# Attention projection on one core: the rotated weights' high and low parts share one stationary tile, and the next chunk's layer-norm statistics are computed ahead of the rotation

## The chip, the cores and the metric

The kernel runs on one core of one Trainium2 chip. The metric is the device time of one execution in microseconds (us). The kernel before took 3239.81 us in the median of three runs (3238.47 to 3241.17).

## What is computed

One transformer block on x of shape 8 x 1024 x 512, in float32. The change lies in the attention's input projection, which is, for each token:

```python
x = layernorm(x)
ct_q = x @ Wd_q + bd_q;   query = ct_q @ Wu_q + bu_q + rope(ct_q @ Wq_r + bq_r)
ct_kv = x @ Wd_kv + bd_kv; key = ct_kv @ Wu_k + bu_k + rope(x @ Wk_r + bk_r)
value = ct_kv @ Wu_v + bu_v
```

Scores, softmax and the output of 16 heads of 32 features follow, then the output projection, a second layer norm and a gated feed-forward layer. `rope` turns pairs of features by an angle that depends on position and feature. With the reference's formula all angles but those of the first 32 features vanish in float32, so that only these 32 features of query and key (64 rows in all) are rotated; for the other 480 the rotated weights are simply added to the plain ones.

## The kernel before

The program has four stages, one after the other: `fold_block` multiplies the down and up weights into one weight each, `project_block` projects, `attend_block` is attention, `mix_block` is everything behind it. The change touches the first two.

**Precision.** Products are made in a float32 format of reduced precision (F32R). So a weight W is kept as W_hi, its rounded value, and W_lo, the rest, and an activation likewise; a product is W_hi x_hi + W_hi x_lo + W_lo x_hi, three matrix products. `fold_block` makes the parts: ScalarE copies the high part (lines 148 to 155), VectorE subtracts it (lines 177, 178, 186, 187, 191). The weights of the 64 rotated rows have tiles of their own, `rot_hi` and `rot_lo`, 128 x 4 x 128 each. Columns 0 to 31 hold the query's rows, 32 to 63 the key's, and columns 64 to 127 are set to zero (line 163).

**The projection** works through 16 chunks of 512 tokens (8 batches, 2 chunks each; batch 0 and batch 7 are written out, the six between are a loop on each engine). `x_in` has two buffers by parity. Each engine has its own program, and they meet through semaphores:

- TensorE, per chunk (`body`, from the rotation on): `rotated` makes 12 products (4 blocks of 128 features, three products each; lines 422 to 424 in `features`) into `ps_r`. Then come 12 items of 12 products: six plain query and key groups, the two groups that hold rotated rows (`q0`, `k0`), four value tiles. Each item takes one of four PSUM banks `ps_p`, and waits for the item four before it to have been read. After item 3 and after item 5 stand two blocks of transposes each (`TURNS`, line 415, eight matmuls of 128 columns) of the next chunk's normalised `x_in`.
- ScalarE: `rot` (line 498) copies rows 0 to 63 of `ps_r` with a bias into `y_rot`; `high` makes the high part of each plain item; `x_hi` the high part of the turned input.
- VectorE: waits for `y_rot`, swaps neighbouring rows (`stream_shuffle`, line 644) into `y_swap`; then `norm` for the next chunk: four `bn_stats` (line 573), four `bn_aggr` (578), variance plus epsilon (581), a wait for `rstd_done`, and four `tensor_scalar` that normalise `x_in` in place (584). Then, in the items' order, the low parts (597), the low parts of the turned input (590), the sums of the rotated groups (607), the value tiles (621).
- GpSimd: waits for the swap, multiplies `y_rot` by cos (548) and `y_swap` by sin (549), adds them in two halves into `y_sum` (555), and only then raises the next chunk's variance to the power -1/2 (`inv_std`, 538).
- The DMA queue of SyncE loads the next-but-one chunk's `x_in` as soon as its buffer has been turned, and stores the high and low parts to DRAM.

The last chunk (15) is different: no next chunk is normalised, and between its products stand the first score products of attention (`max_product`, line 264), whose maxima VectorE reduces (280). One of the four banks that these use is that of `ps_r`, so TensorE first waits for `rot_y` there.

```python
rotated(c, par, lambda: None)
if final:
    pe.wait_ge(rot_y, c + 1)
```

Of the kernel before, what the change touches and what calls it, by code (L numbers as in the profile page):

```python
# [19 lines left out]
F32 = mybir.dt.float32  # L20
F32R = mybir.dt.float32r
# [21 lines left out]
def is_first(c):  # L43

    return type(c) is int and c == 0


def fold_block(nc, sem, t, w, att, drams, load_x):
# [3 lines left out]
    with ExitStack() as ctx:  # L52
# [87 lines left out]
        @block.scalar  # L140
        def _(act):
            for i in range(3 * FC):
                kind, c = divmod(i, FC)
                act.wait_ge(product, i + 1)
                if i == FC:
                    act.wait_ge(loaded[1], n_loads[1])
                if kind == 0:
                    nc.scalar.copy(w["q_hi"][:, c, :], ps_a[i % 2][:, :])
                    nc.scalar.copy(w["rot_hi"][:, c, 0:HD], ps_y[i % 2][:, 0:HD]).then_inc(hi_done, 1)
                elif kind == 1:  # L150
                    act.wait_ge(k_sum, c + 1)
                    nc.scalar.copy(w["k_hi"][:, c, :], k_full[:, c % 2, :])
                    nc.scalar.copy(w["rot_hi"][:, c, HD:2 * HD], wkr[:, c, 0:HD]).then_inc(hi_done, 1)
                else:
                    nc.scalar.copy(w["v_hi"][:, c, :], ps_a[i % 2][:, :]).then_inc(hi_done, 1)

        @block.vector
        def _(dve):

            nc.vector.memset(att["k"][0][ROWS:ROWS + 1, :, :].bitcast(F32), 1.0)  # L160
            nc.vector.memset(att["ones"][:], 1.0).then_inc(att["ones_done"], 1)
            for part in ("rot_hi", "rot_lo"):
                nc.vector.memset(w[part][:, :, 2 * HD:P].bitcast(F32), 0.0)
            nc.vector.memset(bd_cols[:], 1.0).then_inc(bias_sb, 1)
            for i in range(3 * FC):
                kind, c = divmod(i, FC)
                if i == FC:
                    dve.wait_ge(loaded[1], n_loads[1])
                    dve.wait_ge(bias_sb, 1)
                    for j in range(LC):  # L170
                        nc.vector.tensor_scalar(bd_cols[:, j, :], bd_cols[:, j, :], bdkv[:, j:j + 1], None,
                                                ALU.mult).then_inc(bcols, 1)
                a, y = ps_a[i % 2], ps_y[i % 2]
                dve.wait_ge(product, i + 1)
                if kind == 0:
                    dve.wait_ge(hi_done, i + 1)
                    nc.vector.tensor_tensor(w["q_lo"][:, c, :], a[:, :], w["q_hi"][:, c, :], ALU.subtract)
                    nc.vector.tensor_tensor(w["rot_lo"][:, c, 0:HD], y[:, 0:HD], w["rot_hi"][:, c, 0:HD],
                                            ALU.subtract).then_inc(lo_done, 1)
                elif kind == 1:  # L180
                    kf = k_full[:, c % 2, :]
                    nc.vector.tensor_copy(kf[:, 0:HD], a[:, 0:HD])
                    nc.vector.tensor_tensor(kf[:, HD:D], a[:, HD:D], wkr[:, c, HD:D], ALU.add).then_inc(k_sum, 1)
                    dve.wait_ge(k_sum, c + 1)
                    dve.wait_ge(hi_done, i + 1)
                    nc.vector.tensor_tensor(w["k_lo"][:, c, :], kf, w["k_hi"][:, c, :], ALU.subtract)
                    nc.vector.tensor_tensor(w["rot_lo"][:, c, HD:2 * HD], wkr[:, c, 0:HD], w["rot_hi"][:, c, HD:2 * HD],
                                            ALU.subtract).then_inc(lo_done, 1)
                else:
                    dve.wait_ge(hi_done, i + 1)  # L190
                    nc.vector.tensor_tensor(w["v_lo"][:, c, :], a[:, :], w["v_hi"][:, c, :], ALU.subtract).then_inc(lo_done, 1)
            dve.wait_ge(bias_ps, 1)
            rot_q, rot_k = bd_cols[:, 0, 0:FC], bkr
            nc.vector.tensor_tensor(t["bq"][:, :], ps_b[:, 0:FC], buq[:, :], ALU.add)
            nc.vector.tensor_tensor(rot_q, ps_b[:, FC:2 * FC], bqr[:, :], ALU.add)
            nc.vector.tensor_tensor(t["bk"][:, :], ps_b[:, 2 * FC:3 * FC], buk[:, :], ALU.add)
            nc.vector.tensor_tensor(t["bv"][:, :], ps_v[:, :], buv[:, :], ALU.add).then_inc(bias_sb, 1)
            dve.wait_ge(bias_sb, 2)
            for total, rot, row in ((t["bq"], rot_q, 0), (t["bk"], rot_k, HD)):
                nc.vector.tensor_copy(t["br"][row:row + HD, :], rot[0:HD, 0:1])  # L200
                for q in range(HD, P, HD):
                    nc.vector.tensor_tensor(total[q:q + HD, 0:1], total[q:q + HD, 0:1], rot[q:q + HD, 0:1], ALU.add)
                nc.vector.tensor_tensor(total[:, 1:FC], total[:, 1:FC], rot[:, 1:FC], ALU.add)
# [90 lines left out]
def project_block(nc, sem, held, t, w, x_v, x_in, x_loaded, att, grouped, scratch):  # L294
# [18 lines left out]
    with ExitStack() as ctx:  # L313
# [32 lines left out]
        half_set = sem("half_set")  # L346
        rot_zero = sem("rot_zero")
        rot_y = sem("rot_y")
        rot_swap = sem("rot_swap")
        rot_mul = sem("rot_mul")  # L350
        rot_sum = sem("rot_sum")
# [54 lines left out]
        def _(pe):  # L406
# [19 lines left out]
                        between()  # L426
                return m

            def rotated(c, par, between):
                if not is_first(c):  # L430
                    pe.wait_ge(rot_y, c)
                features(ps_r[:, :], par, "rot", slice(0, P), between).then_inc(rot_proj, 1)

            def item(c, par, n, between):
                kind, g = ITEMS[n]
# [21 lines left out]
            def body(i, last):  # L457
                for par in range(CPB):
                    c = i * CPB + par
                    pe.wait_ge(xlo_done, c * FC + FC)  # L460
                    final = last and par == CPB - 1
                    todo = list(range(STEPS - 1)) if final else []

                    def maxima(count):
                        for _ in range(count if todo else 0):
                            max_product(nc, pe, att, ps_m, t["ident"], 0, 0, 1, todo.pop(0))

                    rotated(c, par, lambda: None)
                    if final:
                        pe.wait_ge(rot_y, c + 1)  # L470
                    for n in range(NI):
                        item(c, par, n, lambda: maxima(1))
                        maxima(AFTER[n])
                        if not final:
                            for f in TURNS.get(n, ()):
                                transpose(c + 1, 1 - par, f)
# [55 lines left out]
        def _(pool):  # L532
# [3 lines left out]
            def inv_std(c):  # L536
                pool.wait_ge(ln_step, c * 3 + 3)
                nc.gpsimd.tensor_tensor(rstd[:, :], rstd[:, :], minus_half[:, :], ALU.pow).then_inc(rstd_done, 1)
# [4 lines left out]
            def body(i, last):  # L543
                for par in range(CPB):
                    c = i * CPB + par
                    cs = slice(par * CH, (par + 1) * CH)
                    pool.wait_ge(rot_swap, c + 1)
                    nc.gpsimd.tensor_tensor(y_cos[:, :], y_rot[:, :], t["cos"][:, cs], ALU.mult)  # L548
                    nc.gpsimd.tensor_tensor(y_swap[:, :], y_swap[:, :], t["sin"][:, cs], ALU.mult).then_inc(rot_mul, 1)
# [3 lines left out]
                    for k in range(2):  # L553
# [1 line left out]
                        p_ = nc.gpsimd.tensor_tensor(y_sum[0:HD, k, :], y_cos[rows, :], y_swap[rows, :], ALU.add)  # L555
                        p_.then_inc(rot_sum, 1)
                        pool.wait_ge(rot_sum, c * 2 + k + 1)
                    if not (last and par == CPB - 1):
                        inv_std(c + 1)

            inv_std(0)
            body(0, False)
# [3 lines left out]

        @block.vector
        def _(dve):
            def norm(c, par, loads):
                dve.wait_ge(x_loaded[par], 16 * loads)  # L570
                x = x_in[par]
                for s in range(TPC):
# [6 lines left out]
                v.then_inc(ln_step, 1)  # L579
                dve.wait_ge(ln_step, c * 3 + 2)  # L580
                nc.vector.tensor_scalar(rstd[:, :], mv[:, :, 1], EPS, None, ALU.add).then_inc(ln_step, 1)
                dve.wait_ge(rstd_done, c + 1)
                for s in range(TPC):
                    v = nc.vector.tensor_scalar(x[:, s, :], x[:, s, :], mv[:, s, 0:1], rstd[:, s:s + 1],
# [51 lines left out]
            def body(i, last):  # L636
                for par in range(CPB):
                    c = i * CPB + par
                    more = not (last and par == CPB - 1)
                    dve.wait_ge(rot_y, c + 1)  # L640
                    if not is_first(c):
                        dve.wait_ge(rot_sum, c * 2)
                    dve.sem_inc(held, 1)
                    nc.vector.stream_shuffle(y_swap[:, :], y_rot[:, :], SWAP).then_inc(rot_swap, 1)  # L644
                    if more:
                        norm(c + 1, 1 - par, i + 1 + par)
                    if last and par == CPB - 1:

                        for n in range(NI):
# [12 lines left out]
                        for f in TURNS.get(n, ()):  # L662
                            x_lo(c + 1, 1 - par, f)

            norm(0, 0, 1)
            for f in range(FC):
                x_lo(0, 0, f)
            body(0, False)
# [727 lines left out]
def block_program(nc, x, wdqT, bdq, wuq, buq, wqr, bqr, wkr, bkr, wdkvT, bdkv, wuk, buk, wuv, buv, wo, bo,  # L1396
# [10 lines left out]
    with ExitStack() as ctx:  # L1407
# [29 lines left out]
        with ExitStack() as early:  # L1437
            def sb(name, shape, dt=F32):
# [5 lines left out]
            t["bk"] = sb("bk", [P, FC])  # L1444
            t["br"] = sb("br", [2 * HD, 1])
            t["bv"] = sb("bv", [P, D])
            w = {k: sb("w_" + k, [P, FC, D if len(k) == 4 else P], F32R)
                 for k in ("q_hi", "q_lo", "k_hi", "k_lo", "v_hi", "v_lo", "rot_hi", "rot_lo")}
            x_in = [sb(f"x_in{i}", [P, TPC, D]) for i in range(CPB)]
            x_loaded = [sem(f"x_loaded{i}") for i in range(CPB)]  # L1450
            x_v = x.rearrange("b (h s p) d -> b h p s d", h=CPB, p=P)
# [57 lines left out]
```

## Time and profile before

| | |
|---|---|
| median of three runs | 3239.81 us |
| profiled execution | 3239.41 us |
| its span (first to last instruction) | 3237.6 us |
| mean granted TensorE clock | 0.981 |
| TensorE matmul busy, share of the span | 3097.1 us, 96% |
| VectorE busy | 2201.2 us, 68% |
| GpSimd busy | 2034.4 us, 63% |
| ScalarE busy | 1487.9 us, 46% |

The span is that of one profiled execution; 1.8 us of its time lie outside of it. The busy shares are means over stages with different limits, so they say little about one stage. A matmul's time in the records is longer than the interval to the next one, since matmuls overlap in the array: what one costs in a full stream is the distance between two starts. Times in the rows are microseconds from the span's start unless marked ns; PE is TensorE, PEld its weight loads, DVE VectorE, ACT ScalarE, POOL GpSimd.

### The profile page before, as it was taken

What the parts mean: (1) busy time and instruction counts of PE and PEld (TensorE: products, weight loads), DVE (VectorE), ACT (ScalarE), POOL (GpSimd) and SP (SyncE); (2) the same over time, 40 slices, a digit from 0 to 9 for tenths busy, and PEclk for the clock granted to TensorE, in tenths of its full rate; (3) what the DMA queues carried; (4) which work ended last, traced back from release to release, by engine and by line L of the source; (5) the groups of instructions that cost most, each with busy time, mean ns of one, the idle gap of its engine ahead of it and who ended that gap; (6) DMA issues with size and microseconds to landing.
All of it is one profiled execution on the core that took longest, in us unless ns stands there. A gap on an engine that the chain in (4) does not pass through costs nothing. (4 is left out here: it accounts for less than half of the span.)

```text
span 3237.6 us, 43860 instructions
## 1 busy us (share of the span) xinstructions
PE 3097.1 (96%) x16020; PEld 2049.8 (63%) x16020; DVE 2201.2 (68%) x3337; ACT 1487.9 (46%) x2714; POOL 2034.4 (63%) x654
## 2 busy tenths in 40 slices
PE   7999999989999999999999999999975999999998
PEld 4888888855555555555555555555524778777876
DVE  3555445567777777777777777777718777887784
ACT  1222122226666666666666666666652232233232
POOL 0111112127888888888888888888874566666663
PEclk8999999989999999999999999999987999999999
DMA  3454544652424242424242423333115133233221
GB/s 102 157 188 162 175 167 164 188 144 56 102 57 102 57 102 57 102 57 102 61 100 63 96 68 90 74 85 78 35 49 147 53 105 104 61 95 104 83 73 40
DMA packets 179855, 315.79 MB, mean 98 GB/s; under 512 B 16081, under 2 KB 52081, under 8 KB 179697
## 3 DMA queue, kind: packets, MB, share of 16 engines
q1 hardware_dynamic: 179696, 313.70, 35.1%
q8 instruction: 97, 1.59, 0.2%
q14 instruction: 62, 0.50, 0.1%
HBM read 194.59 MB, written 118.49 MB: 97 GB/s over the span
## 5 line engine op out<-in xcount | busy, mean ns | idle before, releaser
L280 DVE TENSOR_REDUCE part_max<-ps_m 128x1 f32<-128x512 f32 x1984 | 1211.8, 681 | 415.3 <-PE ps_m L264 415.3
L911 POOL TENSOR_TENSOR pairs<-probs 128x2048 f32<-128x2048 f32 x256 | 1169.3, 4577 | 307.3 <-ACT probs L892 302.2
L892 ACT ACTIVATE probs<-ps_s 128x512 f32<-128x512 f32 x2048 | 1036.8, 624 | 429.4 <-PE ps_s L804 357.9
L264 PE MATMUL ps_m<-k_stack,q_stack 96*128 96x512 f32 x1984 | 817.2, 413 | 40.3 <-DVE neg_max L277 34.2
L804 PE MATMUL ps_s<-q_stack,k_stack 97*128 97x512 f32 x2048 | 818.3, 402 | 6.2 <-PEq L313 4.1
L264 PEld LDWEIGHTS ps_m<-k_stack,q_stack 96*128 96x128 f32 x1984 | 377.1, 190 | 307.8 <-DVE part_max L280 136.0
L817 PE MATMUL ps_o<-probs,v_tiles 128*32 128x512 f32 x4096 | 494.8, 601 | 0.0
L804 PEld LDWEIGHTS ps_s<-q_stack,k_stack 97*128 97x128 f32 x2048 | 387.9, 190 | 136.7 <-ACT probs L892 21.7
L548 POOL TENSOR_TENSOR y_cos<-y_rot,cos 64x512 f32<-64x512 f32 x16 | 20.5, 1283 | 475.6 <-DVE y_swap L644 475.6
L915 POOL TENSOR_TENSOR pairs<-pairs 128x2048 f32<-128x2048 f32 x64 | 293.1, 4579 | 5.0
L817 PEld LDWEIGHTS ps_o<-probs,v_tiles 128*32 128x32 f32 x4096 | 107.3, 109 | 233.6 <-issue 177.0
L1274 POOL TENSOR_TENSOR gate<-gate,xs 128x512 f32<-128x512 f32 x64 | 115.2, 1802 | 131.3 <-DVE diff L1340 113.8
L828 PE MATMUL ps_s<-pairs,ones 128*32 128x512 f32 x1536 | 176.7, 592 | 1.3 <-POOL pairs L911 1.3
L1194 ACT ACTIVATE relu<-mix_p 128x512 f32<-128x512 f32 x64 | 38.3, 598 | 240.9 <-PE mix_p L1092 186.0
L1358 DVE TENSOR_TENSOR ka_lo<-relu,ka_hi 128x512 fp32r<-128x512 f32 x64 | 112.8, 1762 | 47.8 <-ACT ka_hi L1188 45.5
L1090 PE MATMUL mix_p<-mix_w_o_hi,o_hi 128*128 128x512 f32 x256 | 103.5, 404 | 42.3 <-DVE o_lo L1384 26.8
L1243 POOL TENSOR_TENSOR xs<-mix_x_in,bo 128x512 f32<-128x512 f32 x64 | 115.0, 1801 | 25.9 <-DMA mix_x_in<-in_x 21.5
L828 PEld LDWEIGHTS ps_s<-pairs,ones 128*32 128x32 f32 x1536 | 49.8, 110 | 116.6 <-issue 113.1
L621 DVE TENSOR_TENSOR st_v<-ps_p,bv 128x512 f32<-128x512 f32 x64 | 44.2, 690 | 98.1 <-PE ps_p L450 98.1
L1090 PE MATMUL mix_p<-mix_w_v_hi,ka_hi 128*128 128x512 f32 x256 | 102.6, 401 | 8.4 <-DVE ka_lo L1358 8.3
L1332 DVE SCALAR_TENSOR_TENSOR mixed<-diff,mu_k,xT 128x512 f32<-128x512 f32 x64 | 109.3, 1747 | 0.6
L1261 POOL TENSOR_TENSOR relu<-relu 128x512 f32<-128x512 f32 x64 | 68.8, 1085 | 64.1 <-ACT relu L1194 64.1
(178 smaller groups left out, 4748.8 us busy)
## 6 DMA issues: line engine op xcount, KB each, us to landing
q_stack<-q_hi_scratch SPq DMA_DIRECT2D x128, 256.0 KB, 5.8
k_stack<-k_hi_scratch SPq DMA_DIRECT2D x64, 512.0 KB, 10.3
x_in<-in_x SPq DMA_DIRECT2D x16, 1024.0 KB, 5.5
q_hi_scratch<-st_hi SPq DMA_DIRECT2D x64, 256.0 KB, 2.3
q_lo_scratch<-st_lo SPq DMA_DIRECT2D x64, 256.0 KB, 2.5
k_hi_scratch<-st_hi SPq DMA_DIRECT2D x64, 256.0 KB, 2.4
k_lo_scratch<-st_lo SPq DMA_DIRECT2D x64, 256.0 KB, 2.7
v_scratch<-st_v SPq DMA_DIRECT2D x64, 256.0 KB, 2.3
```

Of the source, the lines that this page charges most:

```text
L264: nc.tensor.matmul(bank[:, :], att["q"][r][0:ROWS, half, h, q * P:(q + 1) * P], att["k"][r][0:ROWS, h, kc * CH:(kc + 1) * CH], start=True, ...
L280: nc.vector.reduce_max(part_max[:, half, j, kc:kc + 1], bank[:, :], AX).then_inc(att["m_read"], 1)
L804: nc.tensor.matmul(ps_s[v % SR][:, :], ks[r][:, a, kt * P:(kt + 1) * P], qs[r][:, qc, a, :], start=True, stop=True).then_inc(scored, 1)
L817: m = nc.tensor.matmul(ps_o[a * HD:(a + 1) * HD, :], vt[r][:, kt, a * HD:(a + 1) * HD], probs[:, (r * UNITS + u) % PR, k, a, :], start=kt ...
L828: m = nc.tensor.matmul(ps_s[v % SR][a * HD:(a + 1) * HD, :], ones[:, :], pairs[:, w, a, :], start=k == 0, stop=k == SUMS - 1)
L892: nc.scalar.activation(probs[:, (r * UNITS + u) % PR, x // HG, x % HG, :], ps_s[place(u * UT + x) % SR][:, :], ACT.Exp, scale=SCALE).then_ ...
L911: nc.gpsimd.tensor_tensor(pairs[:, w, :, :], probs[:, (r * UNITS + u) % PR, 0, :, :], probs[:, (r * UNITS + u) % PR, 1, :, :], ALU.add).th ...
L915: nc.gpsimd.tensor_tensor(pairs[:, 1, :, :], pairs[:, 0, :, :], pairs[:, 1, :, :], ALU.add).then_inc(pair_done, 1)
L1090: nc.tensor.matmul(out, stat_hi(f), mov_hi(f), start=f == 0, stop=False)
L1243: nc.gpsimd.tensor_tensor(xs[par][:, s, :], x_in[:, s, :], bo[:, :], ALU.add).then_inc(xb_done, 1)
L1274: nc.gpsimd.tensor_tensor(gate[:, s, :], gate[:, s, :], xs[par][:, s, :], ALU.add).then_inc(out_done, 1)
L1358: nc.vector.tensor_tensor(ka_lo[:, g, :], relu[:, g % RELU, :], ka_hi[:, g, :], ALU.subtract).then_inc(kal_done, 1)
```

## The change

One tile `rot` takes the place of `rot_hi` and `rot_lo`. Its columns 0 to 63 hold the high parts of the 64 rotated rows, its columns 64 to 127 their low parts; nothing is zeroed any more. `rotated` makes two products for each of the 4 feature blocks, the tile with x_hi and with x_lo: rows 0 to 63 of `ps_r` then hold the high weights' sum, rows 64 to 127 the low weights' (the product W_lo x_lo, left out before, is now in it). ScalarE copies rows 0 to 63 as before, and VectorE adds rows 64 to 127 to `y_rot`, with a new semaphore `rot_full`, for which TensorE waits where it waited for `rot_y`. `norm` is split: `statistics` (lines 573 to 581) stands ahead of VectorE's wait for the rotation, `normalise` (584) behind the swap as before. On GpSimd `inv_std` of the next chunk stands ahead of the rotation's products.

```diff
-            for part in ("rot_hi", "rot_lo"):
-                nc.vector.memset(w[part][:, :, 2 * HD:P].bitcast(F32), 0.0)
...
-                    nc.vector.tensor_tensor(w["rot_lo"][:, c, 0:HD], y[:, 0:HD], w["rot_hi"][:, c, 0:HD],
+                    nc.vector.tensor_tensor(w["rot"][:, c, 2 * HD:3 * HD], y[:, 0:HD], w["rot"][:, c, 0:HD],
...
-            def rotated(c, par, between):
+            def rotated(c, par):
+
                 if not is_first(c):
-                    pe.wait_ge(rot_y, c)
-                features(ps_r[:, :], par, "rot", slice(0, P), between).then_inc(rot_proj, 1)
+                    pe.wait_ge(rot_full, c)
+                for f in range(FC):
+                    nc.tensor.matmul(ps_r[:, :], w["rot"][:, f, :], xT_hi[par][:, f, :], start=f == 0, stop=False)
+                    m = nc.tensor.matmul(ps_r[:, :], w["rot"][:, f, :], xT_lo[par][:, f, :], start=False, stop=f == FC - 1)
+                m.then_inc(rot_proj, 1)
...
                     if final:
-                        pe.wait_ge(rot_y, c + 1)
+                        pe.wait_ge(rot_full, c + 1)
...
+                    if not (last and par == CPB - 1):
+                        inv_std(c + 1)
                     pool.wait_ge(rot_swap, c + 1)
                     nc.gpsimd.tensor_tensor(y_cos[:, :], y_rot[:, :], t["cos"][:, cs], ALU.mult)
...
-                    if not (last and par == CPB - 1):
-                        inv_std(c + 1)
...
+                    if more:
+                        statistics(c + 1, 1 - par, i + 1 + par)
                     dve.wait_ge(rot_y, c + 1)
+                    nc.vector.tensor_tensor(y_rot[:, :], ps_r[2 * HD:P, :], y_rot[:, :], ALU.add).then_inc(rot_full, 1)
                     if not is_first(c):
                         dve.wait_ge(rot_sum, c * 2)
+                    dve.wait_ge(rot_full, c + 1)
                     dve.sem_inc(held, 1)
                     nc.vector.stream_shuffle(y_swap[:, :], y_rot[:, :], SWAP).then_inc(rot_swap, 1)
                     if more:
-                        norm(c + 1, 1 - par, i + 1 + par)
+                        normalise(c + 1, 1 - par)
```

## Rows read from the trace of the kernel before

**Rows 1.** Windows, chunks 1 to 14: busy PE, PEld, DVE, ACT, POOL; clock; DMA share, GB/s.

```profile
109.57:629.67 520.10, 520.10 (x2410) 433.24 (x2410) 260.80 (x462) 111.77 (x182) 85.41 (x70) 1.00 0.52 175
```

**Rows 2.** Timeline of TensorE, chunk 4: start, duration, instruction.

```profile
258.20 0.39 PE L422 MATMUL ps_rotated<-xT_hi,w_rot_hi 128*128 128x512 f32 x1
...
260.92 0.39 PE L422 MATMUL ps_p<-xT_hi,w_q_hi 128*128 128x512 f32 x1
...
271.81 1.03 PE L415 MATMUL ps_turned<-ident,x_in 128*128 128x128 f32 x8
272.60 0.48 PE L422 MATMUL ps_p<-xT_hi,w_k_hi 128*128 128x512 f32 x1
```

**Rows 3.** Timeline of VectorE, the same chunk; in brackets idle time and its releaser.

```profile
258.40 0.69 DVE L621 TENSOR_TENSOR st_v<-ps_p,bv 128x512 f32<-128x512 f32 x1 [2.03 <-PE ps_p L450]
...
262.08 0.73 DVE L644 STREAM_SHUFFLE y_swap<-y_rot 64x512 f32<-64x512 f32 x1
262.70 2.45 DVE L573 BATCH_NORM_STATS2 ln_stats<-x_in 128x6 f32<-128x512 f32 x4
265.30 0.38 DVE L578 BATCH_NORM_AGGREGATE ln_mv<-ln_stats 128x2 f32<-128x6 f32 x4
265.71 1.18 DVE L581 TENSOR_SCALAR ln_rstd<-ln_mv 128x4 f32<-128x4 f32 x1
269.43 1.92 DVE L584 TENSOR_SCALAR x_in<-x_in,ln_mv,ln_rstd 128x512 f32<-128x512 f32 x4 [2.53 <-POOL ln_rstd L538]
271.25 2.07 DVE L597 SCALAR_TENSOR_TENSOR st_lo<-ps_p,bq,st_hi 128x512 fp32r<-128x512 f32 x3
...
282.11 0.75 DVE L607 SCALAR_TENSOR_TENSOR group<-ps_p,bq,y_sum 128x512 f32<-128x512 f32 x1 [1.11 <-PE ps_p L424]
```

**Rows 4.** Timeline of ScalarE, the same chunk.

```profile
261.12 0.68 ACT L498 ACTIVATE y_rot<-ps_rotated,br 64x512 f32<-64x512 f32 x1 [12.02 <-PE ps_rotated L424]
```

**Rows 5.** Timeline of GpSimd, the same chunk.

```profile
262.88 1.28 POOL L548 TENSOR_TENSOR y_cos<-y_rot,cos 64x512 f32<-64x512 f32 x1 [30.64 <-DVE y_swap L644]
264.13 1.29 POOL L549 TENSOR_TENSOR y_swap<-y_swap,sin 64x512 f32<-64x512 f32 x1
265.58 2.63 POOL L555 TENSOR_TENSOR y_sum<-y_cos,y_swap 32x512 f32<-32x512 f32 x2 [0.16 <-POOL y_swap L549]
268.38 1.01 POOL L538 TENSOR_TENSOR ln_rstd<-ln_rstd,ln_minus_half 128x4 f32<-128x4 f32 x1 [0.17 <-POOL y_sum L555]
```

**Rows 6.** Groups by line, up to 560 us: busy us, mean ns of one.

```profile
L590 DVE TENSOR_TENSOR xT_lo<-ps_turned,xT_hi 128x512 fp32r<-128x512 f32 x56 | 36.0, 680 | 3.1 <-ACT xT_hi L492 3.1
```

**Rows 7.** One line's instructions: ns min/median/max, first and last start.

```profile
L581 DVE TENSOR_SCALAR ln_rstd<-ln_mv x16: 169/1178/1189, 60.3 to 600.0; 128x4 f32<-128x4 f32 x16
```

**Rows 8.** Timeline of VectorE in the last stage, a normalise of the same shape.

```profile
2741.40 3.35 DVE L1317 TENSOR_SCALAR mixed<-xs,mix_mv,mix_rstd 128x512 f32<-128x512 f32 x4 [1.13 <-POOL mix_rstd L1228]
```

**Rows 9.** Timeline of GpSimd at that time.

```profile
2741.34 2.22 POOL L1261 TENSOR_TENSOR relu<-relu 128x512 f32<-128x512 f32 x2
```

**Rows 10.** Timeline of TensorE, the rotation of chunk 0.

```profile
70.08 0.63 PE L423 MATMUL ps_rotated<-xT_lo,w_rot_hi 128*128 128x512 f32 x1
70.51 0.63 PE L424 MATMUL ps_rotated<-xT_hi,w_rot_lo 128*128 128x512 f32 x1
```

**Rows 11.** Timeline of all engines, the start of the fold.

```profile
5.28 0.27 DVE L163 MEMSET w_rot_hi<- 128x256 f32 x1
...
7.16 1.06 PE L117 MATMUL fold_a<-wuq,wdqT 128*128 128x32 f32 x4 [7.16 <-DMA wqr<-in_wqr]
```

**Rows 12.** Timeline of TensorE, the rotation's end in chunk 15.

```profile
633.32 0.50 PE L422 MATMUL ps_p<-xT_hi,w_q_hi 128*128 128x512 f32 x1 [0.77 <-ACT y_rot L498]
```

**Rows 13.** Windows around that wait and where attention begins, columns as in rows 1.

```profile
622.00:634.00 12.00, 11.23 (x50) 9.01 (x49) 3.01 (x6) 0.68 (x1) 0.00 (x0) 1.00 0.48 152
...
686.00:690.00 4.00, 0.02 (x1) 0.05 (x1) 0.27 (x2) 0.00 (x0) 0.00 (x0) 0.58 0.24 70
690.00:694.00 4.00, 4.00 (x8) 2.21 (x8) 0.00 (x0) 3.22 (x7) 0.00 (x0) 0.50 0.82 182
```

More of the change, by code:

```diff
@@ L148, in _ @@
                     nc.scalar.copy(w["q_hi"][:, c, :], ps_a[i % 2][:, :])
-                    nc.scalar.copy(w["rot_hi"][:, c, 0:HD], ps_y[i % 2][:, 0:HD]).then_inc(hi_done, 1)
+                    nc.scalar.copy(w["rot"][:, c, 0:HD], ps_y[i % 2][:, 0:HD]).then_inc(hi_done, 1)
                 elif kind == 1:
@@ L152, in _ @@
                     nc.scalar.copy(w["k_hi"][:, c, :], k_full[:, c % 2, :])
-                    nc.scalar.copy(w["rot_hi"][:, c, HD:2 * HD], wkr[:, c, 0:HD]).then_inc(hi_done, 1)
+                    nc.scalar.copy(w["rot"][:, c, HD:2 * HD], wkr[:, c, 0:HD]).then_inc(hi_done, 1)
                 else:
@@ L186, in _ @@
                     nc.vector.tensor_tensor(w["k_lo"][:, c, :], kf, w["k_hi"][:, c, :], ALU.subtract)
-                    nc.vector.tensor_tensor(w["rot_lo"][:, c, HD:2 * HD], wkr[:, c, 0:HD], w["rot_hi"][:, c, HD:2 * HD],
+                    nc.vector.tensor_tensor(w["rot"][:, c, 3 * HD:P], wkr[:, c, 0:HD], w["rot"][:, c, HD:2 * HD],
                                             ALU.subtract).then_inc(lo_done, 1)
@@ L348, in project_block @@
         rot_y = sem("rot_y")
+        rot_full = sem("rot_full")
         rot_swap = sem("rot_swap")
@@ L466, in maxima @@
                             max_product(nc, pe, att, ps_m, t["ident"], 0, 0, 1, todo.pop(0))
-                    rotated(c, par, lambda: None)
+                    rotated(c, par)
                     if final:
-                        pe.wait_ge(rot_y, c + 1)
+                        pe.wait_ge(rot_full, c + 1)
                     for n in range(NI):
@@ L568, in _, with statistics @@
         def _(dve):
-            def norm(c, par, loads):
+            def statistics(c, par, loads):
                 dve.wait_ge(x_loaded[par], 16 * loads)
@@ L581, in norm, with normalise @@
                 nc.vector.tensor_scalar(rstd[:, :], mv[:, :, 1], EPS, None, ALU.add).then_inc(ln_step, 1)
+            def normalise(c, par):
+                x = x_in[par]
                 dve.wait_ge(rstd_done, c + 1)
@@ L663, in body @@
                             x_lo(c + 1, 1 - par, f)
-            norm(0, 0, 1)
+            statistics(0, 0, 1)
+            normalise(0, 0)
             for f in range(FC):
@@ L1446, in block_program @@
             t["bv"] = sb("bv", [P, D])
-            w = {k: sb("w_" + k, [P, FC, D if len(k) == 4 else P], F32R)
-                 for k in ("q_hi", "q_lo", "k_hi", "k_lo", "v_hi", "v_lo", "rot_hi", "rot_lo")}
+            w = {k: sb("w_" + k, [P, FC, P if k == "rot" else D], F32R)
+                 for k in ("q_hi", "q_lo", "k_hi", "k_lo", "v_hi", "v_lo", "rot")}
             x_in = [sb(f"x_in{i}", [P, TPC, D]) for i in range(CPB)]
```

## The prediction

> **What bounds the kernel now.** I read the stretches of the projection first, then one chunk engine by engine, then the two odd chunks. In the stretch of chunks 1 to 14 [rows 1] the reader sees TensorE busy for all of 520.10 us at the full clock (1.00, 2.4 GHz), VectorE for half, ScalarE and GpSimd for less, the DMA engines for half: 37.15 us for each chunk, and nothing but TensorE to wait for. "Busy" proves little where matmuls overlap, so the start times decide [rows 2]: the 12 products of the rotation take from 258.20 to 260.92, 2.72 us, so one costs 0.2267 us, and the next item follows at once. So what leaves TensorE's stream here shortens the stage, as long as nothing else comes late. Two things are close. The transposes of the next chunk start at 271.81 [rows 2]; the normalising that they read ends at 269.43 + 1.92 = 271.35 [rows 3], 0.46 us earlier. Item 4 starts at 272.60 [rows 2] and needs the first low part, done at about 271.25 + 0.75 = 272.0 (one of the three takes about 0.75, as the sum of the same kind does [rows 3]). The reason for the late normalising stands in the GpSimd rows: the power of -1/2 runs at 268.38, behind all of the rotation's work [rows 5], and VectorE waits 2.53 us for it [rows 3].
>
> **The products.** Twelve become eight: 4 x 0.2267 = 0.907 us for each chunk. For chunks 1 to 14 that is 14 x 0.907 = 12.70 us. The weight loads that go with them run beside other products. The stages ahead and behind keep their work, so the gain should arrive at the end undiminished.
>
> **Chunk 0.** There the rotation's products start 0.43 us apart [rows 10], at the lower clock (1.2 GHz). If the clock rises at the same time as now, four later products at the full clock go: 0.91 us. If it rises after the same products as now, four at the half clock go: 4 x 0.43 = 1.71 us. I take 0.91, since the work ahead of the rotation is unchanged and the rise comes only after it; both ends stay in the range.
>
> **The added sum.** 64 rows by 512 from PSUM, added to SBUF: no row shows it between different halves of the partitions. The nearest is the low part of the turned input, also PSUM with SBUF, 0.680 us [rows 6]. Bounds: 0.68, and twice that, 1.36. I take 0.68, plus a wait for its own result of up to 0.28 us (the swap starts 0.28 us behind the end of `y_rot`, 261.12 + 0.68 [rows 3, 4]).
>
> **The statistics.** They need the next `x_in`, which was loaded a whole chunk earlier (the load waits for transposes of the chunk before), so that no DMA can be late for them; nothing on SyncE's queue moves. Let T be the start of a chunk's rotation. VectorE's last value tile ends at T + 0.89 [rows 3]. The statistics' first two steps take 265.71 - 262.70 = 3.01 us; the third took 1.18 us there [rows 3], but 0.169 in the one of 16 cases in which GpSimd was idle [rows 7], as it will be now. So they end at T + 4.1. `y_rot` is ready at T + 2.7 (in the rows 261.80 - 258.20 = 3.60, less 0.907), so the rotation waits on VectorE for 1.4 us. Then the sum to T + 4.8, its wait and the swap to T + 5.8.
>
> **The power.** `inv_std` moves ahead of three kinds of work on GpSimd, which wait behind it in the queue: cos, sin, the two sums. It runs from T + 4.1 to T + 5.1 (1.01 us [rows 5]), before the swap is done, so nothing waits for it. The rotation's work on GpSimd takes 268.21 - 262.88 = 5.33 us [rows 5], so to T + 11.1. The first sum that needs it starts at 282.11 [rows 3], that is T + 23.9, less 0.9: 12 us to spare.
>
> **The normalising** may start at T + 5.8, with no wait for the power, but beside GpSimd's products, where it ran alone before. What that costs: the last stage has four such instructions that began beside two GpSimd products, and they took 3.35 us [rows 8, 9] against 1.92 alone [rows 3], 1.43 us more for 2.22 us of GpSimd's. Beside four products it would be 1.43 x 2 = 2.9 more, 4.8 in all: it ends at T + 10.6. The bounds are 1.92 (T + 7.7) and one after the other with all of GpSimd's, 5.33 + 1.92 = 7.25 (T + 13.1). The transposes come at T + 13.61 - 0.907 = T + 12.70. At the value taken they have 2.1 us to spare, at the worst end they wait for 0.4 us. The Trainium skill, "SBUF — State Buffer", section "SBUF: two separate sides", speaks against this placing: a VectorE instruction that takes both read ports and a GpSimd instruction exclude each other, the later one being blocked until the first has ended. By that rule alone the worst end would apply, and the sum would be 14 x 0.4 = 5.6 us smaller. The rows agree with the blocking (1.18 against 0.169 us), but in rows 8 and 9 the four did not take the whole sum.
>
> **Chunk 15.** TensorE waits 0.77 us for `y_rot` [rows 12]. It will wait for the sum as well: 0.68 + 0.28 = 0.96 us later, against 0.91 earlier: a loss of 0.05. Bounds: the whole 0.91 kept, or 1.7 us lost with a sum of 1.36. No chunk follows, so there are no statistics in the way.
>
> **The fold.** Two memsets of 0.27 us go from VectorE (one of them in the rows); they lie at 5.28 to 5.8 us, while TensorE waits until 7.16 for the weights [rows 11]. That wait hides them; without it they would be worth 0.5 us. The parts of `rot` are made by the same instructions as before.
>
> **The sum** is -12.70 - 0.91 + 0.05 = -13.6 us, on the profiled execution of 3239.41 us: 3225.8. The median stands 0.4 us above it, so I say 3226.2 us.
>
> **Rivals.**
> *The normalising is late by little.* By the worst end above, 0.4 us before the transposes of 14 chunks: 8 us are left of the gain, 3231.8 us. For it: the blocking in rows 7. Against it: rows 8 and 9, and the work on GpSimd is the same 5.33 us. Chance 0.08; it still is faster.
> *No change.* The interval of 0.2267 us isn't set by the number of products, or the normalising is late by 0.9 us, and the gap gives back what was saved: 3239.8 us. Against the first: 14 chunks run without a gap [rows 1]. Against the second: it needs an end at T + 13.6, beyond the sum of all parts, for instance a sum of 1.36 us and full blocking at once (T + 13.8). Chance 0.06.
> *Slower: a gap that takes the clock with it.* Place: line 415, the transposes of each chunk. If TensorE stands still there, the clock can fall to 1.2 GHz, as it does where attention begins: idle in 686 to 690 at 0.58, then 0.50 for the next eight products [rows 13]. The gap of 0.77 us in chunk 15 left it at 1.00 [rows 12, 13]. So the point is a normalising that ends more than 0.77 us behind the transposes, T + 13.5. Price: 0.8 us of gap and eight products at 0.43 in place of 0.2267, 1.6 us, less 0.907: 1.5 us for each of 14 chunks, 21 us, so about 3261 us. The same bounds speak against it as above. Chance 0.03.
>
> **How the numbers follow.** The forecast as summed has 0.83, and its own range runs from 3223 to 3229: below, 0.8 us more from chunk 0, 0.9 from chunk 15 and the 1.4 us by which the runs shown differ from their median; above, the same 1.4 us and 1.7 us in chunk 15. To hold 8 in 10 with room for the late normalising the range is 3222.5 to 3231.0. About 0.2% (6.5 us) is what a measurement of this kernel can tell from no change. The forecast and the first rival lie beyond it: faster 0.90 (0.83, and most of 0.08); within it 0.07; slower 0.03.
>
> **What would show it.** Right: rotations of eight products at 0.227 us, a chunk of 36.24 us with no idle TensorE, the third step of the statistics at 0.17 us, `normalise` of about 4.8 us that ends some 2 us before the transposes, a wait of about 1.7 us in chunk 15, and later stages as long as before. Wrong: idle time of TensorE ahead of line 415, a granted clock under 1.00 between chunks 1 and 14, a sum well over 0.7 us, or a chunk that is still 37.15 us long.

## The result, and the profile after

The changed kernel took 3224.98 us in the median of six runs (3223.12 to 3227.85), the kernel before 3238.54 (six runs beside it): 13.6 us less, a ratio of 0.9958, 95% interval 0.9945 to 0.9971. The profiled execution of the changed kernel is the slowest of its six, 3227.85 us with a span of 3226.1 us, only 11.5 us below the span before. Up to attention's first product the two traces differ by 13.80 us (689.98 against 676.18); the stages behind it, which the change leaves alone, took 2547.6 us before and 2549.9 here. In the ten traces of this case they take anything from 2544.7 to 2551.0 us, so that these 2.3 us say nothing of the change. The gain is therefore read below from the stage that the change touches, not from the two spans.

The stretch from the rotation of chunk 1 to that of chunk 15, columns as in [rows 1]:

```profile
109.03:616.39 507.36, 507.36 (x2353) 422.70 (x2352) 296.95 (x476) 111.85 (x182) 93.81 (x70) 1.00 0.53 179
```

The 14 chunks took 520.1 us before and take 507.36 now: 36.24 us each, TensorE busy throughout at the full clock. The 12.7 us are all there.

One chunk (T, the start of its rotation, is 254.00), first TensorE, then VectorE and GpSimd, answering to [rows 2, 3, 5]:

```profile
254.00 0.39 PE L433 MATMUL ps_rotated<-xT_hi,w_rot 128*128 128x512 f32 x1
...
255.81 0.39 PE L421 MATMUL ps_p<-xT_hi,w_q_hi 128*128 128x512 f32 x1
...
266.69 1.03 PE L414 MATMUL ps_turned<-ident,x_in 128*128 128x128 f32 x8
```

```profile
254.80 2.46 DVE L576 BATCH_NORM_STATS2 ln_stats<-x_in 128x6 f32<-128x512 f32 x4
...
257.83 0.17 DVE L584 TENSOR_SCALAR ln_rstd<-ln_mv 128x4 f32<-128x4 f32 x1
258.03 0.69 DVE L649 TENSOR_TENSOR y_rot<-ps_rotated,y_rot 64x512 f32<-64x512 f32 x1
...
259.54 4.89 DVE L590 TENSOR_SCALAR x_in<-x_in,ln_mv,ln_rstd 128x512 f32<-128x512 f32 x4
```

```profile
258.08 1.01 POOL L541 TENSOR_TENSOR ln_rstd<-ln_rstd,ln_minus_half 128x4 f32<-128x4 f32 x1 [28.75 <-DVE ln_rstd L584]
259.72 1.55 POOL L553 TENSOR_TENSOR y_cos<-y_rot,cos 64x512 f32<-64x512 f32 x1 [0.63 <-DVE y_swap L654]
261.23 1.46 POOL L554 TENSOR_TENSOR y_swap<-y_swap,sin 64x512 f32<-64x512 f32 x1
262.86 2.71 POOL L560 TENSOR_TENSOR y_sum<-y_cos,y_swap 32x512 f32<-32x512 f32 x2 [0.16 <-POOL y_swap L554]
```

Eight products take 1.81 us, 0.227 each. The normalising needs 4.89 us in place of 1.92, yet it ends at 264.43, T + 10.4, and the transposes start at T + 12.69: 2.3 us to spare, where 0.46 were left before. Its row has no idle time ahead of it any more: the power on GpSimd is done while VectorE adds and swaps.

The 4.89 us are one instruction of 0.53 us, which begins 0.18 us ahead of GpSimd's first product, and three of about 1.5 us, each of which lasts until a product of GpSimd's has ended and some 0.3 us more (rows of the same chunk):

```profile
259.98 1.56 DVE L590 TENSOR_SCALAR x_in<-x_in,ln_mv,ln_rstd 128x512 f32<-128x512 f32 x1
261.48 1.50 DVE L590 TENSOR_SCALAR x_in<-x_in,ln_mv,ln_rstd 128x512 f32<-128x512 f32 x1
262.90 1.52 DVE L590 TENSOR_SCALAR x_in<-x_in,ln_mv,ln_rstd 128x512 f32<-128x512 f32 x1
```

So the two engines take turns, instruction by instruction. That holds for chunks 2 to 14. In chunk 1, with the same program and the same 0.18 us, all four ran through and GpSimd's product was the one to wait; why isn't shown:

```profile
114.56 1.89 DVE L590 TENSOR_SCALAR x_in<-x_in,ln_mv,ln_rstd 128x512 f32<-128x512 f32 x4
114.74 2.87 POOL L553 TENSOR_TENSOR y_cos<-y_rot,cos 64x512 f32<-64x512 f32 x1 [0.54 <-DVE y_swap L654]
```

In chunk 15 TensorE waits longer, as [rows 12] against this row of its timeline:

```profile
619.87 0.50 PE L421 MATMUL ps_p<-xT_hi,w_q_hi 128*128 128x512 f32 x1 [1.50 <-DVE y_rot L649]
```

### The profile page after: what moved, and what is told of

The parts are those of the page before. It is cut to its first block and busy times, and to the rows that moved or that the text cites. A ratio compares the mean times of both kernels' runs of the same rounds, so it can differ in the third digit from the quotient of the medians.

```text
span 3226.1 us, 43727 instructions
## 1 busy us (share of the span) xinstructions
PE 3083.7 (96%) x15956; PEld 2036.6 (63%) x15956; DVE 2237.6 (69%) x3351; ACT 1488.4 (46%) x2714; POOL 2039.6 (63%) x654
## 5 line engine op out<-in xcount | busy, mean ns | idle before, releaser
L541 POOL TENSOR_TENSOR ln_rstd<-ln_rstd,ln_minus_half 128x4 f32<-128x4 f32 x16 | 16.2, 1010 | 416.9 <-DVE ln_rstd L584 416.9
L1369 DVE TENSOR_TENSOR ka_lo<-relu,ka_hi 128x512 fp32r<-128x512 f32 x64 | 112.6, 1760 | 48.8 <-ACT ka_hi L1199 46.5
```

The costliest lines, as they stand in the source:

```text
L1369: nc.vector.tensor_tensor(ka_lo[:, g, :], relu[:, g % RELU, :], ka_hi[:, g, :], ALU.subtract).then_inc(kal_done, 1)
```

## The experiments

All times are medians; ratios are against the kernel before, run on the same chip. "The stretch" is from the rotation of chunk 1 to that of chunk 15, 520.06 us before and 507.36 us in the changed kernel. T is the start of a chunk's rotation.

**The products alone.** From the changed kernel:

```diff
                     if more:
-                        statistics(c + 1, 1 - par, i + 1 + par)
                     dve.wait_ge(rot_y, c + 1)
...
+                        statistics(c + 1, 1 - par, i + 1 + par)
                         normalise(c + 1, 1 - par)
```

and `inv_std` behind the rotation on GpSimd, as before.

> Eight products and the added sum, but statistics and inverse deviation where they were before. Theory (TensorE's stream sets the stage, and the new order is the cover): the swap starts at about T + 3.82 in place of T + 3.88 (T is the start of a chunk's rotation), so the normalising ends at about T + 13.1 as before, while the transposes now want it at T + 12.70. TensorE waits about 0.45 us ahead of the transposes in each of 15 chunks, some 6.5 us in all, and the time is about 3231.5 us, half of the gain. Rival (the new order is not needed): no such wait, about 3225 us.

3229.15 us, ratio 0.9967 (0.9957 to 0.9977). The stretch is 512.09 us, 0.34 us more for each chunk than in the changed kernel. VectorE and TensorE in one chunk (T = 255.39):

```profile
266.32 1.92 DVE L590 TENSOR_SCALAR x_in<-x_in,ln_mv,ln_rstd 128x512 f32<-128x512 f32 x4 [2.54 <-POOL ln_rstd L541]
```

```profile
267.86 0.39 PE L423 MATMUL ps_p<-xT_hi,w_k_lo 128*128 128x512 f32 x1
268.37 1.09 PE L414 MATMUL ps_turned<-ident,x_in 128*128 128x128 f32 x8
```

The wait for the power is back, and the normalising ends at 268.24, T + 12.85. The transposes start 0.51 us behind the last product instead of 0.23. The records hide most of that gap under the modelled end of the product before (0.39 us), so it is read from the starts. So the theory stands, with 0.34 us for the 0.45 expected. The time alone would not tell: 3229.15 us lies between the 3231.5 of the theory and the 3225 of the rival, and the interval of the ratio overlaps that of the changed kernel. The 4.7 us are shown by the stretch.

**The order alone.** The kernel before, with `norm` split, `statistics` ahead of the wait for `rot_y` and `inv_std` ahead of the rotation's products; twelve products, no sum.

> Twelve products as before, only the new order of statistics and inverse deviation. Theory: no gain by itself, 3238.5 us within 0.1%, since TensorE has no gap in chunks 1 to 14 that an earlier normalising could close; the normalising takes about 4.9 us and ends near T + 10, 3.5 us ahead of the transposes. Rival (the order brings some of the 13.6 us): 3230 us or less.

3239.66 us, ratio 0.9997 (0.9988 to 1.0006), the stretch 520.06 us. The order brings nothing by itself; what it does is to keep the products' gain. The normalising took 5.8 us there and ended at T + 10.9, not 4.9 and T + 10 as expected: in chunks 1 to 14 GpSimd's first product began 0.05 us ahead of it, so that all four instructions took about 1.5 us, where in the changed kernel the first one is free.

**Half of the products again.**

```diff
-                    nc.tensor.matmul(ps_r[:, :], w["rot"][:, f, :], xT_hi[par][:, f, :], start=f == 0, stop=False)
-                    m = nc.tensor.matmul(ps_r[:, :], w["rot"][:, f, :], xT_lo[par][:, f, :], start=False, stop=f == FC - 1)
+                    m = nc.tensor.matmul(ps_r[:, :], w["rot"][:, f, :], xT_hi[par][:, f, :], start=f == 0, stop=f == FC - 1)
```

> The changed kernel with four products in the rotation: the low parts of the activations are left out of the 64 rotated rows. Theory: 64 more products of 0.2267 us go, 14.5 us, so about 3210.5 us; the normalising (end at T + 10.4) is still ahead of the transposes (T + 11.8). Rival (something else bounds the stage just below): less than half of that, 3218 us or more.

3209.02 us, ratio 0.9905 (0.989 to 0.9919); the stretch is 494.66 us, once more 12.70 us less. The price of a product holds on both sides of the change. TensorE still waits for nothing in the stretch; the normalising ends at T + 10.4, 1.4 us ahead of the transposes.

**The normalising beside an idle GpSimd.**

```diff
                         statistics(c + 1, 1 - par, i + 1 + par)
+                        normalise(c + 1, 1 - par)
                     dve.wait_ge(rot_y, c + 1)
...
-                    if more:
-                        normalise(c + 1, 1 - par)
```

> The changed kernel with the normalising moved ahead of the sum and the swap, so that it runs while GpSimd is idle. Theory (blocking between the normalising and GpSimd's products): four instructions take 1.92 us and not 4.89, the cos product 1.28 and not 1.55; the normalising ends near T + 7.3, the rotation's sums near T + 14.3, long before T + 22; the time stays at 3225 us within 1.5 us, as nothing on TensorE waits for either. Rival (4.89 us come from the place behind the swap, not from GpSimd): still 4.9 us.

3226.73 us, ratio 0.9958 (0.9946 to 0.9969), the stretch 507.36 us. VectorE and GpSimd in one chunk (T = 252.96):

```profile
258.09 1.92 DVE L590 TENSOR_SCALAR x_in<-x_in,ln_mv,ln_rstd 128x512 f32<-128x512 f32 x4 [1.12 <-POOL ln_rstd L541]
```

```profile
261.70 1.29 POOL L553 TENSOR_TENSOR y_cos<-y_rot,cos 64x512 f32<-64x512 f32 x1 [3.65 <-DVE y_swap L655]
262.96 1.28 POOL L554 TENSOR_TENSOR y_swap<-y_swap,sin 64x512 f32<-64x512 f32 x1
```

1.92 us again, and GpSimd's products at 1.29 and 1.28: the 4.89 us came from running beside them, and so did their 1.55 and 1.46. This run moves the place as well; chunk 1 of the changed kernel, with the old place and 1.89 us, speaks against the place as the cause. Hidden or not, it costs no time here: the stretch and the ratio are those of the changed kernel, though the median is 1.7 us above the 3225 expected.

**How much is to spare.** Four, then eight more statistics whose results nothing reads:

```diff
+                for n in range(4):
+                    nc.vector.bn_stats(spare[:, n, :], x[:, n % TPC, :])
                 for s in range(TPC):
                     v = nc.vector.bn_stats(stats[:, s, :], x[:, s, :])
```

> The changed kernel with four more statistics instructions for each chunk, whose result nothing reads, about 2.4 us of VectorE ahead of the sum. Theory (the normalising has 2.3 us to spare, T + 10.4 against T + 12.70): it now ends at about T + 12.9, so TensorE waits some 0.2 us in each of 15 chunks, and 2.4 us once ahead of chunk 0: about 3230 us. Rival (more to spare than that): no waits in the chunks, 3227 us.

3231.4 us, ratio 0.9981 (0.9971 to 0.999), the stretch 511.83 us, 4.47 us more. Chunk 1, where the normalising takes 1.89 us, has no wait; each of the other thirteen is 0.34 us longer. The 2.3 us to spare are used up by 2.4 us of work, as the theory has it, and the gap is some 0.1 us longer than expected.

> The same with eight more, about 4.9 us. Theory: the normalising ends at about T + 15.3, 2.6 us late in each of 15 chunks; the clock stays at 1.00, so 39 us and 4.9 us once: about 3269 us. Rival (the third rival of the prediction): gaps of 2.6 us take the clock to its lower level for a part of each chunk, 1.6 us or more for each, so 3290 us or more, and a granted clock well under 1.00 in the stretch.

3278.46 us, ratio 1.0129 (1.0114 to 1.0145): between the two expectations, and neither holds. The stretch is 556.2 us, 48.8 us more, at a mean clock of 0.97. Chunk 1 again has no wait. The other thirteen show the same idle 2.41 or 2.42 us ahead of the transposes (2.33 in the last), but they are of two kinds, as these two, one behind the other, with columns as in [rows 1]:

```profile
228.31:267.19 38.88, 36.47 (x169) 30.11 (x168) 26.05 (x42) 8.09 (x13) 6.58 (x5) 1.00 0.46 162
267.19:307.70 40.51, 38.09 (x170) 31.43 (x168) 26.05 (x42) 8.19 (x13) 6.58 (x5) 0.96 0.45 155
```

```profile
282.47 1.61 PE L415 MATMUL ps_turned<-ident,x_in 128*128 128x128 f32 x8 [2.42 <-DVE x_in L593]
...
284.30 0.63 PE L423 MATMUL ps_p<-xT_lo,w_k_hi 128*128 128x512 f32 x1
284.73 0.63 PE L424 MATMUL ps_p<-xT_hi,w_k_lo 128*128 128x512 f32 x1
```

Four of the thirteen are 2.65 us longer than without the gap, at a clock of 1.00: there the gap is all that is lost. Nine are 4.2 to 4.3 us longer, at 0.96: behind the gap the products start 0.43 us apart, which is the lower level, and the price on top of the gap is 1.6 us. Thirteen gaps of 2.65 and nine times 1.6 make 48.9 of the 48.8 us. So the mechanism of the prediction's third rival exists, and at its price of 1.6 us, but not behind every gap, and it needs a gap that the change never came near. Which gaps take the clock with them isn't shown.

**The wait of chunk 15 later.** TensorE waits for the sum only ahead of the first score product that writes the rotation's bank:

```diff
+                            if todo[0] == 2:
+                                pe.wait_ge(rot_full, c + 1)
                             max_product(nc, pe, att, ps_m, t["ident"], 0, 0, 1, todo.pop(0))
...
-                    if final:
-                        pe.wait_ge(rot_full, c + 1)
```

> The changed kernel with the wait for the sum in chunk 15 moved to the first product that writes the rotation's bank (the third score product). Theory: TensorE's wait of 1.50 us goes, and the stretch from the last rotation's start to attention's first product falls from 59.8 us to about 58.5: about 1 us faster than the changed kernel, less than the runs differ. Rival (VectorE's maxima set the pace of chunk 15): the wait comes back later in the chunk, and the stretch stays 59.8 us.

3222.57 us, ratio 0.995 (0.9937 to 0.9964). The wait is gone from TensorE's list, and from the rotation's start (615.69 us) to attention's first product are 58.0 us, against 59.8 in both traces of the changed kernel:

```profile
673.69 2.73 PE L815 MATMUL ps_s<-q_stack,k_stack 97*128 97x512 f32 x5 [3.73 <-PEq L311]
```

So 1.8 us, more than the 1.50 of the wait (the 3.73 us that the row puts down to TensorE's own sequencer, PEq, are 3.6 to 3.7 in the traces of the changed kernel). The rest is in the starts: idle time counts from the modelled end of the product before. In the changed kernel the first product behind the wait starts 1.89 us after the last of the rotation, where 0.23 is the step of a full stream, and the next one 0.34 us later: 1.66 + 0.11 us. The changed kernel beside it:

> The changed kernel once more, beside the others on their chip: 3225 us within 1.5 us, 0.9958 of the kernel before.

3225.86 us, ratio 0.9962 (0.9948 to 0.9975). The version with the late wait is ahead in the stretch; that it is faster as a whole isn't shown, since the intervals overlap.

## Why the prediction came out right, and where its steps missed

The forecast was 3226.2 us from a median of 3239.81, a gain of 13.6 us; measured were 3224.98 against 3238.54, also 13.6 us. That the two agree to the tenth is luck: the interval of the ratio allows 9.4 to 17.8 us, and three small terms missed in both directions. The main term, 12.70 us, is shown. By its steps:

- **The products.** 12.70 us forecast, 12.7 in the stretch, and the same again with four products. Right.
- **Chunk 0.** 0.91 us forecast. From its rotation to that of chunk 1 were 40.12 us before, 39.06 in the profile after and 37.92 in the repeated run: 1.1 and 2.2 us less. But the products' starts come down to 0.23 us apart at about 75.6 us in the first two and at 73.4 in the third, and the order alone, with twelve products and the rise at 73.7, needs 39.23. Between traces in which the clock rises at about the same moment the difference is 1.05 to 1.3 us; the rest of the 2.2 us is the clock's and not the change's. So the forecast was somewhat low.
- **The added sum.** 0.68 forecast, 0.69 measured. The statistics ended at T + 4.0 (forecast 4.1), their third step took 0.17 us (forecast 0.169).
- **The normalising.** 4.8 us and an end at T + 10.6 forecast, 4.89 and T + 10.4 measured. The Trainium skill, "SBUF — State Buffer", section "SBUF: two separate sides", has the blocking: of a GpSimd instruction and one of VectorE that takes the ports shared by the two, the one that starts first keeps them for the whole instruction, and the other is held up. The rows agree with it, taken one instruction at a time: each of the normalising's instructions waits for one product at most. The prediction took the rule for the whole group instead, and so had all of GpSimd's 5.33 us in its worst end. That the estimate by the number of products came so near is in part luck: with the same products the four took 1.89 us in chunk 1 and 5.8 in the run with the order alone. The fourth experiment has the 1.92 us with GpSimd idle.
- **GpSimd's own time.** Missed: the prediction left its products at 5.33 us; they took 5.85 (259.72 to 265.57), since the blocking goes both ways. It cost nothing, as the sums are wanted 11 us later.
- **Chunk 15.** A wait of 1.7 us and a loss of 0.05 forecast; the wait is 1.50, 0.73 longer than before, so that 0.18 is kept. The allowance of 0.28 us for handing over the sum was the mis-sized term; 0.73 less the sum's 0.69 leave 0.04.
- **Ahead of chunk 0.** Missed: the fold was costed at nothing, but the rotation of chunk 0 starts 0.48 us later than before (69.97 against 69.49). VectorE's first statistics come behind an idle 0.66 us that the profile puts down to its own sequencer; in the kernel before and in the one with the order alone it is 0.30, in all eight traces with the new tile 0.65 to 0.67. Why is open. The other 0.1 us lies further ahead, where the traces differ by 0.3 among themselves.
- **The rivals.** The late normalising didn't come, but the first experiment shows that it would have without the new order: 0.34 us a chunk. No other wait took its place: in chunks 1 to 14 TensorE waits for nothing.

## What to carry to other kernels

Where one engine's stream has no gap in a stage, cost a change by the interval between starts, and then list what was only just in time: here 0.46 us ahead of the transposes would have taken a third of the gain. A step that buys no time alone, such as the new order, can be what lets another one pay. Leave to spare what blocking by a neighbour may cost, and look whether a wait for a shared bank stands earlier than its first writer needs.

## What the runs showed of the hardware

- VectorE's normalising and GpSimd's products slow each other, in turns of one instruction: four instructions take 1.92 us alone, 4.89 beside GpSimd when the first of them begins 0.18 us ahead, and 5.8 when GpSimd begins 0.05 us ahead. Two of those products take 1.55 and 1.46 us in place of 1.29 and 1.28. In one chunk the four went through in 1.89 us and the product took 2.87. One instruction of 128 x 4 elements took 1.18 us beside GpSimd and 0.17 without, but the statistics 2.45 beside its products [rows 3, 5] and 2.46 without: not every instruction of VectorE's is slowed.
- A gap of 0.3 us in each chunk left the granted clock of the stretch at 1.00. Of thirteen gaps of 2.4 us, nine were followed by products 0.43 us apart and cost 1.6 us more than the gap, four were not.
- The same program's clock rose from its lower to its upper level at about 73.4 us in one execution and 75.6 us in another (granted clock from 73 to 75 us 0.91 and 0.50); chunk 0 took 37.92 and 39.06 us.
